# Delta stage with half-height inversion products and scores taken chunk by chunk, select stage with 17-row score products

**Trace summary.** The page is one execution under the profiler, slowest core; times in us unless marked ns, Lnnn a source line. Parts: engine busy times, 40 slices in busy tenths (PEclk is TensorE's granted clock), DMA queues, the critical chain, the costliest instruction groups (busy, mean ns, idle before and its releaser), DMA issues. The chain is left out here.

```text
span 3533.6 us, 47792 instructions
## 1 busy us (share of the span) xinstructions
PE 2965.2 (84%) x17546; PEld 2217.2 (63%) x17546; DVE 2387.3 (68%) x5825; ACT 1272.1 (36%) x2465; POOL 188.5 (5%) x181
## 2 busy tenths in 40 slices
PE   4999955898999999993679898988889888488887
PEld 2656633454699999991357666665657677355554
DVE  6877724545577777777678788788888785354542
ACT  2343211221244444441353544444453542133332
POOL 0000000004311011100000000000000000000000
PEclk8999966999999999997789899989899997599988
DMA  2000053003399998975211111111111100100000
GB/s 67 15 22 18 13 131 47 12 6 114 138 318 318 325 318 314 323 265 194 78 49 37 43 40 37 37 37 37 40 61 34 46 19 1 63 13 25 13 19 13
DMA packets 203644, 326.79 MB, mean 92 GB/s; under 512 B 37449, under 2 KB 157522, under 8 KB 202258
## 3 DMA queue, kind: packets, MB, share of 16 engines
q1 hardware_dynamic: 196930, 305.97, 26.2%
q0 software_dynamic: 6480, 17.77, 1.3%
HBM read 275.18 MB, written 48.50 MB: 92 GB/s over the span
## 5 line engine op out<-in xcount | busy, mean ns | idle before, releaser
L767 PE MATMUL ex_ps<-ex_xbT,ex_w 128*128 128x128 f32 x4544 | 530.8, 275 | 0.5 <-issue 0.5
L767 PEld LDWEIGHTS ex_ps<-ex_xbT,ex_w 128*128 128x128 f32 x4544 | 524.1, 192 | 4.6 <-issue 0.7
L1386 PE MATMUL de_ps<-de_hT,de_w 128*128 128x512 f32 x640 | 316.8, 641 | 24.0 <-DMA de_w<-in_w_kqv_dram 18.9
L896 ACT ACTIVATE ex_t<-ex_ps,ex_b 128x128 f32<-128x128 f32 x568 | 208.8, 368 | 335.1 <-PE ex_ps L767 308.7
L711 PE MATMUL ex_ps<-ex_xT,ex_w 128*128 128x512 f32 x512 | 229.3, 604 | 12.5 <-DVE ex_gl L1008 9.1
L1386 PEld LDWEIGHTS de_ps<-de_hT,de_w 128*128 128x128 f32 x640 | 124.8, 205 | 152.8 <-issue 144.8
L1008 DVE SCALAR_TENSOR_TENSOR ex_gl<-ex_ps,ex_b,ex_t 128x128 f32<-128x128 f32 (+1 forms) x316 | 123.6, 391 | 135.7 <-ACT ex_t L896 68.5
L711 PEld LDWEIGHTS ex_ps<-ex_xT,ex_w 128*128 128x128 f32 x512 | 97.5, 194 | 131.2 <-issue 114.3
L1828 DVE SCALAR_TENSOR_TENSOR de_ya<-de_kx,de_taps,de_ya 128x512 f32<-128x512 f32 x192 | 142.4, 750 | 32.1 <-ACT de_ya L1636 27.6
L1008 DVE SCALAR_TENSOR_TENSOR ex_gm<-ex_ps,ex_b,ex_t 128x128 f32<-128x128 f32 (+1 forms) x316 | 121.6, 385 | 48.0 <-ACT ex_t L869 42.4
L1581 PE MATMUL de_ps<-de_qx,de_kx 128*128 128x128 f32 x512 | 85.4, 334 | 78.1 <-ACT de_qx L1648 78.0
(11 more groups left out here) (382 smaller groups left out, 5663.1 us busy)
## 6 DMA issues: line engine op xcount, KB each, us to landing
ex_w<-in_w_all_dram SPq DMA_DIRECT2D x144, 1024.0 KB, 6.3
ex_w<-in_w_all_dram SPq DMA_DIRECT2D x72, 512.0 KB, 8.5
de_w<-in_w_kqv_dram SPq DMA_DIRECT2D x80, 256.0 KB, 2.9
de_ab<-alpha_d SPq DMA_DIRECT2D x8, 2048.0 KB, 7.2
ex_xb<-ex_xs_d SPq DMA_DIRECT2D x71, 129.0 KB
ex_xs_d<-ex_blank SPq DMA_DIRECT2D x71, 128.5 KB, 7.8
ex_w<-ex_y_d SPq DMA_DIRECT2D x16, 512.0 KB, 6.2
mx_xin<-in_x_dram SPq DMA_DIRECT2D x8, 512.0 KB, 3.9
```

The costliest lines, as they stand in the source:

```text
L767: m = pe.matmul(ps[:, n % 4, x * BLK:(x + 1) * BLK], w[:, k, part * HID + c * P:part * HID + (c + 1) * P], xbT[sx][:, k, :], start=(k == 0 ...
L896: act.activation(t1[:, n % 2, 0:BLK], ps[:, n % 4, 0:BLK], ACT.Identity, bias=b13[s][:, 0, n:n + 1]).then_inc(t1_ready, 1)
L1386: m = pe.matmul(ps[:, n % 2, :], w[:, g % SLOTS, k, n % 2 * P:(n % 2 + 1) * P], hT[:, k, :], start=(k == 0), stop=(k == KT - 1))
```

**Timings so far.**

| | before |
|---|---|
| median of 3 runs | 3537.03 us (3535.35 to 3543.79) |
| profiled execution: time / span | 3535.35 us / 3533.6 us |
| mean granted TensorE clock | 0.906 of full |
| busy: TensorE matmul | 2965.2 us (84%) |
| busy: VectorE | 2387.3 us (68%) |
| busy: ScalarE | 1272.1 us (36%) |

**Task.**

```python
# delta rule, 8 heads, key size 128, value size 64; q, k, v = silu(causal 4-tap conv(x @ W)); q, k normalised
def step(state, inp):
    q_t, k_t, v_t, a_t, b_t = inp
    retained = jnp.einsum('bhvk,bhk->bhv', state, k_t)
    rk = retained[..., None] * k_t[:, :, None, :]
    vk = v_t[..., None] * k_t[:, :, None, :]
    state = a4 * (state - b4 * rk) + b4 * vk
    return (state, jnp.einsum('bhvk,bhk->bhv', state, q_t))

# select: the 256 tokens with the largest gate attend to each other, 16 heads of 16
scores = jnp.einsum('bqhd,bkhd->bhqk', q, k) / jnp.sqrt(16.)
o = jnp.einsum('bhqk,bkhd->bqhd', softmax(scores), v).reshape(B, C, D) @ Wo
out = zeros.at[arange(B)[:, None], idx].set(o * gate_sel[..., None])
```

**Patch.**

- x5 multiplies by the 32 columns of its own diagonal block, where it took 64 (its own and a neighbour's).
- y6 contracts over the 64 partitions 0 to 63 and takes all 128 columns of DG as its stationary operand; it contracted over 128 partitions, half of them zero, with 64 columns.
- x6 contracts over the partitions 64 to 127, where it contracted over 128, half of them zero. The memsets of these zeros on GpSimd and the semaphore `rest` go.
- The scores of the tail are taken chunk by chunk for all heads, in two pairs of PSUM banks, behind the last convolution of the queries, and VectorE scales them between the convolutions of the next item; they were taken head by head between the convolutions of the queries. The two halves of the query sums stand between the chunks on TensorE, and ScalarE does the third step of the next item ahead of the last two squares.
- In the select stage a score product reads 17 rows where it read 32.

```diff
--- before.py
+++ after.py
@@ -1276,7 +1276,7 @@
         negc, bk = scT[:, 0, :, :], scT[:, 1, :, :]
 
         names = ("loaded zeroed folded w0 w1 w2 hT_ld bg_ld ab_ld cl_ld x_ld out_st "
-                 "pj up ks qs su os gk ktp y5p x5p rest x11p nrow nqt y6p x6p vtp nqm gq oTp opp "
+                 "pj up ks qs su os gk ktp y5p x5p x11p nrow nqt y6p x6p vtp nqm gq oTp opp "
                  "cp tap u ktr dd xc xt x5 x11 x6 sq sqo oTr "
                  "cv act st vs ud od dg scl xb y5 y6 vbr pq nqr yf outr xz dvA dvB dvC dvD").split()
         s = {n: sem(n) for n in names}
@@ -1344,7 +1344,7 @@
                         weights(0, 3, True)
                     else:
                         weights(b, 4, False)
-                        sp.wait_ge(s["pq"], pb * H + H)
+                        sp.wait_ge(s["pq"], pb * NC + NC)
                     sp.dma_start(ab[:, :, :], alpha_d[b].unsqueeze(0).broadcast_to([P, H, SEQ])).then_inc(s["ab_ld"], 16)
                     sp.dma_start(bg[:, :, :, :], bg_d[b]).then_inc(s["bg_ld"], 16)
                     for g in range(4 if pb is None else 5, GROUPS):
@@ -1423,7 +1423,7 @@
                     if b is not None:
                         proj(b, V0 + n)
 
-                pe.wait_ge(s["pq"], pb * H + H)
+                pe.wait_ge(s["pq"], pb * NC + NC)
                 pe.wait_ge(s["vbr"], pb * NC + NC)
                 u_products(0)
                 value(0)
@@ -1505,11 +1505,7 @@
                     if c >= 2:
                         pe.wait_ge(s["x6"], b * NC + c - 1)
                     for hd in range(H):
-                        n = c * H + hd
-                        back = 1 if n == BL - 1 else 0
-                        col = hd * HALF - back * Q
-                        m = pe.matmul(ps[0:HALF, 4 + c % 2, col:col + HALF], Y5[:, c % 2, hd, :],
-                                      XTd[:, n - back:n - back + 2, :].rearrange("p a b -> p (a b)"),
+                        m = pe.matmul(ps[0:HALF, 4 + c % 2, hd * Q:(hd + 1) * Q], Y5[:, c % 2, hd, :], XTd[:, c * H + hd, :],
                                       start=True, stop=True, skip_group_check=True)
                     m.then_inc(s["x5p"], 1)
 
@@ -1527,7 +1523,7 @@
                     if c >= 2:
                         pe.wait_ge(s["y6"], b * NC + c - 1)
                     for hd in range(H):
-                        m = pe.matmul(ps[HALF:P, 2 + c % 2, hd * HALF:(hd + 1) * HALF], DG[:, c, hd, HALF:P], X11[:, c % 2, hd, :],
+                        m = pe.matmul(ps[:, 2 + c % 2, hd * HALF:(hd + 1) * HALF], DG[0:HALF, c, hd, :], X11[0:HALF, c % 2, hd, :],
                                       start=True, stop=True, skip_group_check=True)
                     m.then_inc(s["y6p"], 1)
 
@@ -1536,7 +1532,7 @@
                     if c >= 2:
                         pe.wait_ge(s["x6"], b * NC + c - 1)
                     for hd in range(H):
-                        m = pe.matmul(ps[0:HALF, 4 + c % 2, hd * HALF:(hd + 1) * HALF], Y6[:, c % 2, hd, :], XT[:, c, hd, HALF:P],
+                        m = pe.matmul(ps[0:HALF, 4 + c % 2, hd * HALF:(hd + 1) * HALF], Y6[HALF:P, c % 2, hd, :], XT[HALF:P, c, hd, HALF:P],
                                       start=True, stop=True, skip_group_check=True)
                     m.then_inc(s["x6p"], 1)
 
@@ -1550,9 +1546,7 @@
                 next_key(b, EARLY + 1)
                 if pb is not None:
                     pe.wait_ge(s["outr"], pb + 1)
-                x11(0), x11(1)
-                pe.wait_ge(s["rest"], 2 * b + 2)
-                y6(0), y6(1), x6(0), x6(1)
+                x11(0), x11(1), y6(0), y6(1), x6(0), x6(1)
                 y5(2), y5(3)
                 next_key(b, EARLY + 2)
                 x5(2), x5(3)
@@ -1573,15 +1567,17 @@
                     for n in range(VTL):
                         m = pe.transpose(ps[:, 4 + c, n * P:(n + 1) * P], vx[:, n, 3 + c * C:3 + (c + 1) * C], ident[:, :])
                     m.then_inc(s["vtp"], 1)
-                for hd in range(H):
-                    pe.wait_ge(s["act"], b * CONV + Q0 + hd + 1)
-                    if hd >= 2:
-                        pe.wait_ge(s["pq"], b * H + hd - 1)
-                    for c in range(NC):
-                        m = pe.matmul(ps[:, 2 + hd % 2, c * C:(c + 1) * C], kc(b, hd, c), qc(hd, c), start=True, stop=True, skip_group_check=True)
+                pe.wait_ge(s["act"], b * CONV + CONV)
+                pe.wait_ge(s["vbr"], b * NC + NC)
+                pe.wait_ge(s["x6"], b * NC + NC)
+                for c in range(NC):
+                    if c >= 2:
+                        pe.wait_ge(s["pq"], b * NC + c - 1)
+                    for hd in range(H):
+                        m = pe.matmul(wide(pair(c))[:, hd, :], kc(b, hd, c), qc(hd, c), start=True, stop=True, skip_group_check=True)
                     m.then_inc(s["gq"], 1)
-                pe.wait_ge(s["vbr"], b * NC + NC)
-                sum_queries(b, 0), sum_queries(b, 1)
+                    if c % 2 == 0:
+                        sum_queries(b, c // 2)
                 pe.wait_ge(s["nrow"], b + 1)
                 for c in range(NC):
                     m = pe.transpose(ps[:, 6, c * C:(c + 1) * C], tmp[:, c * C:(c + 1) * C], ident[:, :])
@@ -1696,7 +1692,7 @@
                     act.wait_ge(s["xt"], b + 1)
                     for lo in (0, 1):
                         m = act.activation(XT[2 * lo * Q:(2 * lo + 1) * Q, c, :, (2 * lo + 1) * Q:(2 * lo + 2) * Q],
-                                           heads(4 + c % 2)[lo * Q:(lo + 1) * Q, :, 0:Q], ACT.Copy)
+                                           ps[lo * Q:(lo + 1) * Q, 4 + c % 2, 0:H * Q].rearrange("p (h t) -> p h t", t=Q), ACT.Copy)
                     m.then_inc(s["x5"], 1)
 
                 def x11(c):
@@ -1779,10 +1775,11 @@
                     for hd in range(4):
                         square(hd)
                     next_step(0), next_step(1)
-                    square(4), square(5), square(6), square(7)
+                    square(4), square(5)
+                    next_step(2)
+                    square(6), square(7)
                     act.wait_ge(s["nqm"], b * H + H)
                     act.activation(tmp, ps[:, 7, :], ACT.Copy).then_inc(s["nrow"], 1)
-                    next_step(2)
                     next_step(3)
                     next_cp(7)
                     next_step(4)
@@ -1802,9 +1799,6 @@
                 if b:
                     pool.wait_ge(s["up"], (b - 1) * NC + NC)
                 pool.memset(Xc, 0.0).then_inc(s["xz"], 1)
-                pool.wait_ge(s["xc"], b + 1)
-                pool.memset(X11[HALF:P, :, :, :], 0.0).then_inc(s["rest"], 1)
-                pool.memset(Y6[0:HALF, :, :, :], 0.0).then_inc(s["rest"], 1)
 
         @block.vector
         def _(dve):
@@ -2038,27 +2032,16 @@
                     values(0), values(1)
                     conv(15)
                     values(2), values(3)
-                    dve.tensor_copy(ae[:, :, :], ab[:, :, :].rearrange("p h (c t) -> p c h t", t=C)[:, :, :, C - 1]).then_inc(s["nqr"], 1)
-
-                    def scores(hd):
-                        dve.wait_ge(s["gq"], b * H + hd + 1)
-                        dve.tensor_tensor(PQ[:, :, hd, :], ps[:, 2 + hd % 2, :].rearrange("p (c t) -> p c t", t=C),
-                                          ab[:, hd, :].rearrange("p (c t) -> p c t", t=C), ALU.mult).then_inc(s["pq"], 1)
-
-                    conv(16)
-                    scores(0), scores(1)
-                    conv(17)
-                    scores(2), scores(3)
-                    conv(18)
-                    scores(4)
-                    conv(19)
-                    scores(5)
+                    for n in range(16, CONV):
+                        conv(n)
                     cA.end()
                     if b < BATCH - 1:
                         cA.start(b + 1)
                     next_conv(0)
-                    scores(6), scores(7)
+                    dve.tensor_copy(ae[:, :, :], ab[:, :, :].rearrange("p h (c t) -> p c h t", t=C)[:, :, :, C - 1]).then_inc(s["nqr"], 1)
                     for c in range(NC):
+                        dve.wait_ge(s["gq"], b * NC + c + 1)
+                        dve.tensor_tensor(PQ[:, c, :, :], wide(pair(c)), ab[:, :, c * C:(c + 1) * C], ALU.mult).then_inc(s["pq"], 1)
                         next_conv(c + 1)
                     dve.wait_ge(s["nqt"], b + 1)
                     dve.tensor_copy(nq[:, :, :].rearrange("p c (i j) -> p c i j", j=NQ),
@@ -2077,6 +2060,7 @@
     PAD = 32
     QUAD = P // PAD
     NQ = H // QUAD
+    KROWS = DH + 1
     SCALE = DH ** -0.5
     ctx = ExitStack()
     own = []
@@ -2130,7 +2114,7 @@
         block = ctx.enter_context(nc.Block())
         tok = lambda x, b: x[b].rearrange("(t p) d -> p t d", p=P)
         steps = [(b - 1 if b else None, b if b < BATCH else None) for b in range(BATCH + 1)]
-        rows = lambda i: slice(i * PAD, (i + 1) * PAD)
```

(1 more changed line is left out.)

**Outcome.** The edit cost 3.4% of the run time.

The kernel after took 3658.51 us (median of 4 runs, 3657.68 to 3662.07) where the kernel before took 3536.19 us beside it: a ratio of 1.0344, 95% interval 1.0326 to 1.0363, or 122 us slower. The mean granted TensorE clock of the profiled executions went from 0.906 to 0.866. The first projection of the delta stage and the first transpose of the select stage start at 1704.5 and 3065.4 us before, at 1713.2 and 3165.7 us after. So the delta stage grew from 1360.9 to 1452.5 us, 91.6 us, and the select stage, up to the end of the span, from 468.2 to 497.2 us, 29.0 us. The 9 us ahead of them lie in stages that the change leaves alone.

What follows compares the result with a forecast made beforehand. The prediction took TensorE to bound each item's inversion and VectorE's convolutions the tail. It summed 3537 + 27 (wide y6) + 20 (tail) = 3584 us, and predicted 3582 us, range 3545 to 3622.

Steps and rivals of the forecast that it cites:

- The direction: Whole kernel: the change makes it slower, chance 0.82, against 0.11 for faster and 0.07 for the same.
- the wider y6: Delta stage inversion: 128 stationary columns in place of 64 add 1.7 us per pair of chunks, 27 us in all.
- the tail: Delta stage, end of each item: scores wait for the last convolution, adding about 2.5 us an item, 20 us in all.
- halving the rows of y6 and x6 costs nothing: Delta stage inversion: cost goes by stationary columns, so half the rows in y6 and x6 were priced at nothing.
- The walk through the order: Delta stage tail: following the new order by earlier durations, the next scan begins 2 to 4 us later beyond the inversion's share.
- the 17 rows in the select scores cost nothing: Select stage: score products reading 17 rows were priced at zero.
- The sentence on the slower side: Slower side of the forecast: half-filled products might leave the clock low for longer; no size or chance of its own.

**Why the prediction was wrong.**

The forecast was 3582 us, 3545 to 3622; the kernel took 3658.51 us. The direction was right, and so was one of the two terms of the sum, the wider y6; the other, the tail, had the wrong sign, and the main cause was priced at nothing.

**The main cause.** The delta stage handles the eight batch items one after the other. The change makes y6 and x6 use 64 rows of the array instead of 128 (in the other 64 one operand held only zeros), and makes y6 load 128 stationary columns instead of 64. Together these two made the kernel 96 us slower (3627.66 against 3531.62 us), of the 122 us that the change costs. Half the rows alone cost nothing (3535.25 against 3539.98 us, ratio 0.9996, 0.9983 to 1.0009), the wide operand alone 33 us (3573.14 us). The other 63 us or so come only from the two together, and they are clock: with both, in the fifth item, the granted clock fell within y6 (0.74 over its 4.9 us, TensorE busy throughout) and stood at 0.50, 1.2 GHz, in the x6 behind it; with either one alone it stayed at 1.00 over the same products in the first seven items. The eighth, the last, is an exception: there it was low over some of them with either one alone (0.50 with half the rows, 0.66 with the wide y6). So full rows are no guarantee; they kept the clock where half rows lost it in seven items of eight. Everything behind them then pays until the clock comes back, also what the change does not touch: in the kernel after the 32 records of y5 took 7.09 us instead of 3.79 us. With the full, zero-filled rows put back, in the select stage too, and all else of the change kept, the kernel took 3569.47 us, 38 us over the kernel before. Two things stay open: whether the rows of y6 or those of x6 count for more, as they were always changed together, and by what means the rows act on the clock.

**Step: halving the rows of y6 and x6 costs nothing.** This is the step that failed. The forecast let a small product's cost go by its stationary columns alone, from rows that all used 128 rows of the array, and gave the rows no term. On the pace of the records that is right: the shortest y6 is 272 ns in the kernel after and 275 ns with 128 rows and the same 128 columns. What a record costs at the full clock says nothing of whether the clock stays full. The Trainium skill ("TensorE: Matmul & The Clock Gate", section "LDWEIGHTS (loading the stationary operand)") puts the cost of a weight load on its columns and not on its rows. The trace agrees with that on the pace: 32 records take 3.79 us with 128 columns and 2.08 us with 64, and 64 rows with 64 columns take 2.08 us as well. The same page (section "What's actually happening") says that the gate sets the clock by how busy the engine has recently been. In the kernel after, the records of one y6 pair keep the engine busy for all of 5.50 us, and the clock falls to 0.66 over them; so a busy share of 100% in the profile is no sign that the clock will hold.

**Step: the wide y6 adds 1.7 us per pair of chunks, 27 us in all.** Right as a mechanism, and a little small in size: 33 us alone (interval 26 to 38), and 3.6 us in the stretch of each item. It was found by its columns in the trace of before, where products with 128 and with 64 stationary columns stand side by side.

**Step: the tail adds 20 us.** Wrong in sign. The new order of the tail alone took 7 us off (ratio 0.9981, 0.9966 to 0.9995). The walk through the order had the scores start at the low clock and priced the second half of the query sums at the 3.47 us that it took before. Only the first chunk's scores came out slow (3.67 us for 16 records in the kernel after): the 32 records of the next two took 3.84 us, where 32 took 5.45 us before, and the second half of the query sums 1.57 and 1.56 us. With the new order alone the stretch from the value transposes to the scan stayed at 35.4 us on average, so it cost nothing there. In the kernel after it is shorter, 33.7 us instead of 36.3 us in the fifth item, but that is no merit of the order: with half the rows and the wide y6 and the old tail it is 32.6 to 34.5 us in the first seven items. The gain showed ahead of the transposes: 30.2 us from the first y5 to them in all of the first seven items, where five of them took over 33 us before. In four of those five TensorE had waited 2.47 to 2.57 us ahead of y5 and then took 4.81 to 5.11 us over it, in the fifth item at a clock of 0.75; with the new order alone it waited 1.12 us, and y5 took 3.79 us, its pace at the full clock. Which part of the new order shortens that wait was not followed further.

**Step: the 17 rows in the select scores cost nothing.** The rows priced at nothing, a second time. Alone they cost 25 us (3565.06 against 3539.98 us; ratio 1.0065, 1.0047 to 1.0082). The stage of that kernel ran 500.2 us at a mean clock of 0.78; with 32 rows it ran 468.2 us at 0.87. The shortest score product is 374 ns in both. The 15 rows that the change drops hold zeros.

**The sentence on the slower side**, that half-filled products might leave the clock low, pointed at the cause, though at the clock's staying low and not at its falling under load; it got no term in the sum and too little room in the range. In parts: 96 for y6 and x6, 25 for the select stage and -7 for the tail make 114 of 122 us. The remaining 8 us are within the intervals of these runs. The narrower x5 was not run alone; with full rows, the wide y6 and the new tail it added nothing in five of the first seven items, and its part in the rest is open.

**What to carry to other kernels.**

When a product is cut to fewer rows, compare the granted clock of the whole stretch before and after, and not only the shortest duration of a record: here fewer rows left the shortest duration as it was and cost the clock. Zeros that fill the partitions of a small product cost TensorE nothing in pace here (2.08 us for 32 records either way), and in two stages the clock was higher with them. When two parts of a change are judged each alone, run them together as well: 0 and 33 us alone were 96 us together.

**What the runs showed of the hardware that was not expected.**

- The granted clock can fall from 1.00 to 0.50 while TensorE's records leave no gap. In the fifth item it did so within 32 records of 64 rows and 128 stationary columns (4.9 to 5.5 us at a mean of 0.66 to 0.74). In the first seven items it did not within 32 records of 128 rows and 128 columns (3.79 us at 1.00), nor of 64 rows and 64 columns (2.08 us at 1.00). In the last item, where no projections stand between the small products, it also fell within 128 rows and 128 columns (5.40 us at 0.66).
- Rows that add only zeros bear on the clock: the kernels with and without them differ by some 84 us, clock 0.899 against 0.866 over the span. In y6 and x6 these rows had zeros in one operand, in the select scores in both.
- In the select stage 17 rows in place of 32, in products that alternate between two of the four groups of 32 rows at a time, lowered the mean clock of the stage from 0.87 to 0.78 at the same shortest duration.
